# Four tables of tiles, eight result buffers, longer batches of sends and a merged final sum in a routed expert layer

### What does this kernel compute?

```python
x = x + conv_attention(group_norm(x))          # 32 x 16 x 16 x 64, window attention and a 3x3 convolution
t = to_tokens(x)                               # 8192 tokens of 64 channels
t = t + axial_attention(layer_norm(t))         # gated
# the last layer, a mixture of 8 experts, top 2 per token, on layer_norm(t):
logits = flat @ router_w.T
topk_probs, topk_idx = top_k(softmax(logits), 2)
gates = one_hot(topk_idx) weighted by topk_probs / sum(topk_probs)
h = silu(flat @ w1[e].T) * (flat @ w3[e].T)    # hidden size 682
y = h @ w2[e].T
t = t + sum over e of gates[:, e] * y[:, e]
```

### Which lines change?

There are four tables, after three, five, seven and eight chunks, so tiles 0 to 4 need three chunks, 5 to 12 five, 13 to 20 seven, the rest eight. GpSimd sends the first two and a half chunks in pairs as before, the next one and a half in fours, and the last four chunks in sixes (the third piece of each chunk is a four), one piece ahead of each of the scatters 0 to 11. Result buffers and their gate and row numbers go round by eight instead of four; the loop in the program runs over eight tiles a turn. The final sums move into the same block: SyncE waits for all scatters and loads in four parts, VectorE adds in eight parts, and SyncE and ScalarE store. VectorE's routing work beside tiles 0 to 7 gets the fourth table.

```diff
-    return (4, 6, PAIRS)[table]
+    return TABLES[table]                     # TABLES = (3, 5, 7, PAIRS)
+def sure_tiles(table):
+    return 2 * chunks_in_table(table) * PAIR * P // SLOT - EXPERTS + 1
 def table_of(k):
+    return next(t for t in range(len(TABLES)) if k < sure_tiles(t) or t == len(TABLES) - 1)
...
+        OUTS = 8
+        ex_gate = [tmp(f"ex_gate{i}", [P, R]) for i in range(OUTS)]
+        ex_id = [tmp(f"ex_id{i}", [P, R], I32) for i in range(OUTS)]
+        out = [tmp(f"ex_out{i}", [P, R, C]) for i in range(OUTS)]
+        added = [sem(f"ex_added{i}") for i in range(OUTS)]
...
             @block.sync
             def _(eng):
...
+                eng.wait_ge(oc_n, FTILES)
+                all_added(eng)
+                for q in range(QUARTERS):
+                    some = slice(q * QTILES, (q + 1) * QTILES)
+                    for k, into in enumerate((first, second)):
+                        eng.dma_start(into[:, some, :], s.chosen_out[k * TOK:(k + 1) * TOK, :].rearrange("(p t) c -> p t c", p=P)[:, some, :]
+                                      ).then_inc(fin_in[q], 16)
+                for q in range(PARTS_OUT):
+                    eng.wait_ge(sum_n, q + 1)
+                    for j in (2, 3):
+                        store(eng, q, j)
...
-                def send(m, first, last):
+                def send(m, first, last, at_once):
...
-                        eng.wait_ge(sent[m], 16 * 2 * (t + 1))
+                        if (t + 1 - first) % at_once == 0 or t == last - 1:
+                            eng.wait_ge(sent[m], 16 * 2 * (t + 1))
...
-                for m in range(5):
-                    send(m, 0, PAIR)
+                send(0, 0, PAIR, 1)
+                send(1, 0, PAIR, 1)
+                send(2, 0, 4, 1)
+                send(2, 4, PAIR, 2)
+                send(3, 0, PAIR, 2)
                 for k in range(FTILES):
+                    m, piece = 4 + k // 3, k % 3
+                    if m < PAIRS:
+                        send(m, (0, 3, 6)[piece], (3, 6, PAIR)[piece], 3)
                     scatter(k)
-                    if k < 12:
-                        send(5 + k // 4, k % 4 * 2, k % 4 * 2 + 2)
...
-                def keep(k, buf, quarter):
-                    if sym(k) or k >= 4:
-                        eng.wait_ge(added[buf], adds(quarter))
+                def keep(k, ring, eights):
+                    buf, quarter = ring % 4, 2 * eights + ring // 4
+                    if sym(k) or k >= OUTS:
+                        eng.wait_ge(added[ring], adds(eights))
...
+                    if (k, c) == (6, 1):
+                        count_full(3)
+                    if (k, c) == (6, 4):
+                        list_full(3)
+                    if (k, c) == (7, 0):
                         rank_rests()
...
-                    if (k, c) == (7, 1):
-                        keep_table(2)
+                    if (k, c) == (7, 4):
+                        keep_table(3)
...
-def finish(nc, s, out, sem):
+                for q in range(PARTS_OUT):
+                    eng.wait_ge(fin_in[q * QUARTERS // PARTS_OUT], 32)
                     eng.tensor_tensor(first[:, part(q), :], first[:, part(q), :], second[:, part(q), :], ALU.add).then_inc(half_n, 1)
                     eng.wait_ge(half_n, q + 1)
                     eng.tensor_tensor(s.x1[:, part(q), :], s.x1[:, part(q), :], first[:, part(q), :], ALU.add).then_inc(sum_n, 1)
```

More of the change, by code:

```diff
@@ L999, with dispatch_and_experts @@
 RING = 6
+TABLES = (3, 5, 7, PAIRS)
 def chunks_in_table(table):
-    return (4, 6, PAIRS)[table]
+    return TABLES[table]
+def sure_tiles(table):
+    return 2 * chunks_in_table(table) * PAIR * P // SLOT - EXPERTS + 1
 def table_of(k):
-    return 0 if k <= 2 * chunks_in_table(0) * PAIR * P // SLOT - EXPERTS else 1 if k <= 2 * chunks_in_table(1) * PAIR * P // SLOT - EXPERTS else 2
-def dispatch_and_experts(nc, s, a, sem):
+    return next(t for t in range(len(TABLES)) if k < sure_tiles(t) or t == len(TABLES) - 1)
+PARTS_OUT = 8
+def dispatch_and_experts(nc, s, a, out_dram, sem):
     with ExitStack() as own:
@@ L1045, in dispatch_and_experts @@
         added_to, table_f = tmp("rt_added_to", [P, FTILES]), tmp("rt_table_f", [P, FTILES])
-        table = [tmp(f"rt_table{i}", [P, FTILES], I32) for i in range(3)]
-        owner_raw, owner = tmp("rt_owner_raw", [P, FTILES], I32), [tmp(f"rt_owner{i}", [P, FTILES], I32) for i in range(3)]
+        table = [tmp(f"rt_table{i}", [P, FTILES], I32) for i in range(4)]
+        owner_raw, owner = tmp("rt_owner_raw", [P, FTILES], I32), [tmp(f"rt_owner{i}", [P, FTILES], I32) for i in range(4)]
         x = [tmp(f"ex_x{i}", [P, R, C + ROW]) for i in range(4)]
-        ex_gate = [tmp(f"ex_gate{i}", [P, R]) for i in range(4)]
-        ex_id = [tmp(f"ex_id{i}", [P, R], I32) for i in range(4)]
+        OUTS = 8
+        ex_gate = [tmp(f"ex_gate{i}", [P, R]) for i in range(OUTS)]
+        ex_id = [tmp(f"ex_id{i}", [P, R], I32) for i in range(OUTS)]
         xt = [tmp(f"ex_xt{i}", [P, SLOT]) for i in range(2)]
@@ L1055, in dispatch_and_experts @@
         both = tmp("ex_both_halves", [P, R, C])
-        out = [tmp(f"ex_out{i}", [P, R, C]) for i in range(4)]
+        out = [tmp(f"ex_out{i}", [P, R, C]) for i in range(OUTS)]
         H = HCHUNKS * SLOT
@@ L1076, in dispatch_and_experts @@
             sem(f"ex_{n}") for n in ("gate", "x", "xt", "w13", "w2", "h1", "h3", "act", "h", "y", "y_copied", "o", "o_halves", "o_copied"))
-        added = [sem(f"ex_added{i}") for i in range(4)]
+        added = [sem(f"ex_added{i}") for i in range(OUTS)]
         slot_x = s.slot_x[:, :].rearrange("(k p r) c -> k p r c", p=P, r=R)
@@ L1080, in dispatch_and_experts @@
         EARLY = 8
-        ROUNDS = (TOK * 2 // SLOT - 1 - EARLY) // 4
+        ROUNDS = (TOK * 2 // SLOT - 1 - EARLY) // OUTS
         STEPS = 2 * PAIRS
@@ L1084, in dispatch_and_experts @@
         Z = PAIR + 1
-        FIRST = 9
         def home_of_x(m):
@@ L1108, in run @@
             for k in range(EARLY):
-                body(k, k % 4, k // 4)
+                body(k, k % OUTS, k // OUTS)
             if tables is not None:
[L1111 to L1116, removed]
+                eng.wait_ge(tables, 4)
+            with eng.Fori(EARLY // OUTS, EARLY // OUTS + ROUNDS) as i:
+                for u in range(OUTS):
+                    body(OUTS * i + u, u, i)
+            for k in range(EARLY + OUTS * ROUNDS, FTILES):
+                body(k, k % OUTS, k // OUTS)
         def depth(k):
@@ L1130, in before_last, with part, all_added, store @@
             return sym(k) or k < LAST
+        EIGHTH = TILES // PARTS_OUT
+        first, second = (s.xt[:, i * TILES * C:(i + 1) * TILES * C].rearrange("p (t c) -> p t c", c=C) for i in range(2))
+        fin_in = [sem(f"fin_loads{q}") for q in range(QUARTERS)]
+        half_n, sum_n, stored = sem("fin_first_added"), sem("fin_both_added"), sem("fin_stored")
+        out_rows = out_dram.rearrange("b r c e -> b (r c) e").rearrange("b (g j) e -> j b g e", j=4)
+        def part(q):
+            return slice(q * EIGHTH, (q + 1) * EIGHTH)
+        def all_added(eng):
+            for i, landed in enumerate(added):
+                eng.wait_ge(landed, adds(len(range(i, FTILES, len(added)))))
+        def store(eng, q, j):
+            eng.dma_start(out_rows[j][:, part(q), :], s.x1[j * BATCH:(j + 1) * BATCH, part(q), :]).then_inc(stored, 16)
         def adds(n):
@@ L1154, in _ @@
                     eng.dma_start(x[k % 4][:, :, 0:C], src[:, :, 0:C]).then_inc(x_in[k % 4], 16)
+                eng.wait_ge(oc_n, FTILES)
[9 more added lines that the diff above has]
+                        store(eng, q, j)
+                eng.wait_ge(stored, 16 * PARTS_OUT * 4)
             @block.gpsimd
@@ L1193, in scatter @@
                     for j in range(R):
-                        eng.indirect_dma_start(s.chosen_out[:, :], bass.IndirectOffsetOnAxis(ex_id[k % 4][:, j:j + 1].bitcast(U32), 0),
-                                               out[k % 4][:, j, :], None, bounds_check=2 * TOK - 1, oob_is_err=False).then_inc(added[k % 4], 16)
+                        eng.indirect_dma_start(s.chosen_out[:, :], bass.IndirectOffsetOnAxis(ex_id[k % OUTS][:, j:j + 1].bitcast(U32), 0),
+                                               out[k % OUTS][:, j, :], None, bounds_check=2 * TOK - 1, oob_is_err=False).then_inc(added[k % OUTS], 16)
                 eng.wait_ge(s.blank_n, 16)
-                for m in range(5):
-                    send(m, 0, PAIR)
+                send(0, 0, PAIR, 1)
[3 more added lines that the diff above has]
+                send(3, 0, PAIR, 2)
                 for k in range(FTILES):
+                    m, piece = 4 + k // 3, k % 3
+                    if m < PAIRS:
+                        send(m, (0, 3, 6)[piece], (3, 6, PAIR)[piece], 3)
                     scatter(k)
-                    if k < 12:
-                        send(5 + k // 4, k % 4 * 2, k % 4 * 2 + 2)
```

(75 more changed lines are left out.)

### What does the profiler show before the change?

How to read it: one execution, slowest core, us unless ns; L and a number is a source line. 1 busy time by engine, 2 the same in 40 slices (tenths; PEclk the granted TensorE clock), 3 DMA queues, 4 the chain that set the end, 5 groups by cost and what they waited for, 6 DMA issues and landing times. The chain is left out here.

```text
span 1058.1 us, 24131 instructions
## 1 busy us (share of the span) xinstructions
PE 857.7 (81%) x8576; PEld 520.7 (49%) x8576; DVE 600.8 (57%) x1359; ACT 475.7 (45%) x933; POOL 412.2 (39%) x524
## 2 busy tenths in 40 slices
PE   4683999999997899799984187889984999999720
PEld 4453677787776566577763132233321333334410
DVE  1360777778784567368785055755542456555513
ACT  1131666666664344355450054544541455555410
POOL 0000455555553010004455445555555444444550
PEclk9875999999997799999996589999997999999955
DMA  6226000000003960000000211122102111111108
GB/s 179 59 80 112 24 10 10 10 10 7 10 6 112 340 213 2 3 3 19 18 19 19 49 39 45 31 52 52 40 21 58 34 44 43 37 42 43 26 2 238
DMA packets 103175, 57.15 MB, mean 54 GB/s; under 512 B 68005, under 2 KB 97537, under 8 KB 103104
## 3 DMA queue, kind: packets, MB, share of 16 engines
q1 hardware_dynamic: 85568, 45.56, 16.6%
q0 software_dynamic: 9088, 8.55, 2.7%
q10 hardware_dynamic: 8448, 2.10, 0.9%
HBM read 26.02 MB, written 28.97 MB: 52 GB/s over the span
## 5 line engine op out<-in xcount | busy, mean ns | idle before, releaser
L1691 DVE TENSOR_TENSOR norm_T<-norm_T,bank 114x512 f32<-114x512 f32 (+7 forms) x234 | 143.5, 636 | 207.8 <-ACT norm_T L1420 166.4
L1307 PE MATMUL bank<-ex_xt,ex_w 64*114 64x512 f32 (+7 forms) x936 | 218.1, 589 | 37.0 <-DVE norm_T L1691 26.4
L1194 POOL DMA_INDIRECT chosen_out<-ex_out,ex_id x156 | 155.6, 998 | 163.2 <-DVE ex_out L1651 102.2
L1187 POOL DMA_INDIRECT slot_x<-rows,slots x128 | 124.2, 971 | 141.7 <-DMA slot_x<-rows,slots 83.3
L1420 ACT ACTIVATE norm_T<-bank 114x512 f32<-114x512 f32 (+7 forms) x234 | 128.5, 558 | 108.8 <-PE bank L1307 81.4
L1307 PEld LDWEIGHTS bank<-ex_xt,ex_w 64*114 64x114 f32 x936 | 77.6, 179 | 127.8 <-issue 90.5
L462 POOL TENSOR_TENSOR probs<-shifted,win_rden 128x512 f32<-128x512 f32 x64 | 66.7, 1043 | 103.6 <-DVE win_rden L656 97.0
L1317 PE MATMUL bank<-norm_T,ex_w 114*64 114x512 f32 (+7 forms) x468 | 104.6, 584 | 0.0
L1317 PEld LDWEIGHTS bank<-norm_T,ex_w 114*64 114x64 f32 x468 | 31.4, 144 | 70.2 <-issue 58.7
L642 DVE TENSOR_REDUCE win_max<-ps_s 128x8 f32<-128x512 f32 x64 | 43.9, 685 | 36.0 <-PE ps_s L502 36.0
L1413 ACT ACTIVATE norm_T<-bank 128x512 f32<-128x512 f32 (+7 forms) x39 | 21.8, 559 | 84.9 <-PE bank L1317 48.3
(11 more groups left out here) (261 smaller groups left out, 1501.3 us busy)
## 6 DMA issues: line engine op xcount, KB each, us to landing
slot_x<-blank SPq DMA_DIRECT2D x1, 17028.0 KB, 56.3
ex_x<-slot_x SPq DMA_DIRECT2D x39, 132.0 KB
ex_x<-slot_x SPq DMA_DIRECT2D x39, 128.0 KB
w_in<-in_L_ffn_w_dram SPq DMA_DIRECT2D x24, 168.0 KB
chosen_out<-ex_out,ex_id POOLq DMA_INDIRECT x156
wlocal_in<-in_L_conv_w_local_dram SPq DMA_DIRECT2D x2, 1152.0 KB, 7.5
norm_T<-in_x_dram SPq DMA_DIRECT2D x4, 512.0 KB, 8.8
residual<-in_x_dram SPq DMA_DIRECT2D x4, 512.0 KB, 7.5
```

What stands on the lines that cost most here:

```text
L1187: eng.indirect_dma_start(s.slot_x[:, :], bass.IndirectOffsetOnAxis(slot[:, k, tile:tile + 1], 0), rows[m % RING][:, k, t, :], None).then_i ...
L1194: eng.indirect_dma_start(s.chosen_out[:, :], bass.IndirectOffsetOnAxis(ex_id[k % 4][:, j:j + 1].bitcast(U32), 0), out[k % 4][:, j, :], Non ...
L1307: eng.matmul(ps[b][0:HCHUNK, 0:width(k)], w13[par][halves(i), c * HCHUNK:(c + 1) * HCHUNK], xt[par][halves(i), 0:width(k)], start=True, st ...
L1691: eng.tensor_tensor(h[par][:, c, 0:width(k)], act[c % DEEP][:, 0:width(k)], ps_3[c % deep3(k)][0:HCHUNK, 0:width(k)], ALU.mult).then_inc(h ...
```

### How fast was the old version?

| what | value |
|---|---|
| time, median of 3 runs | 1061.86 us (1055.18 to 1063.55) |
| profiled execution: own time / span in the trace | 1059.85 us / 1058.1 us |
| PE busy | 857.7 us (81%) |
| DVE busy | 600.8 us (57%) |
| ACT busy | 475.7 us (45%) |
| POOL (GpSimd) busy | 412.2 us (39%) |

### What did the forecast say?

From 570 to 800 us GpSimd's sends were taken to bound the kernel, then TensorE, then a serial tail. Terms of 47 + 3 + 10 = 60 us gave about 1001 us, range 984 to 1024.

### Faster or slower?

The kernel now needs 2.3% less time.

| | before | changed |
|---|---|---|
| median of 10 runs | 1061.2 us (1055.18 to 1068.71) | 1037.6 us (1032.55 to 1046.85) |
| ratio, 95% interval | | 0.9771 (0.973 to 0.9812) |
| span of the profiled execution | 1058.1 us | 1031.2 us |

The account below looks back on a forecast made before the run.

Parts of the forecast that it names:

- The first tile starts about 34 us earlier with three chunks: Start: TensorE idles 34.97 us until its first tile at 604.54; needing three chunks, not four, it starts near 570.
- Six sends take GpSimd about 9 us in place of 11: Middle, GpSimd's sends: back to back every 1.28 us, six take about 9.1 us instead of 11.2 in pairs.
- Chunk seven lands at 711 us, tile 13 starts at 716 us, then 9.2 us a tile, so tile 17 at 755: Middle: chunk seven lands about 711, just as TensorE reaches tile 13; tile 17 starts near 755 instead of 802.60.
- the term of 47 us: Middle: tile 17 starts near 755 us instead of 802.60, 47 us earlier, the largest part of the 60 us sum.
- The 22 tiles behind tile 17 lose a slow start, perhaps 3 us more: Late stretch: the 22 tiles behind tile 17 lose a slow, cold start, perhaps 3 us more.
- Eight buffers remove VectorE's wait for old scatters: Middle: eight buffers remove the waits of `keep` for a scatter, 4.46 us at 778.50; tiles then run at 9.2 us.
- The tail gives 10 us: Tail: last scatter to first load shrinks from 11.9 to about 3 us, giving 9; halved parts give 1 to 2.
- The strongest way to end slower: six sends in flight crowd out loads and scatters: Middle: landings stretch, tiles 13 and 21 wait again, VectorE late; gains eaten, about 1075 us; chance of slower 0.02.

### Why was the prediction wrong?

The main cause of the shortfall: while GpSimd issues a long run of indirect DMAs without a pause, TensorE's results reach ScalarE and VectorE late, and the change turned runs of at most six, between the first thirteen tiles, into runs of eight and ten. Those tiles took 181.6 us in place of 145.3. With a pause behind every scatter up to tile 32 and all else of the change kept, no activation was over 3 us late (16 were without), the same tiles took 153.7 us, and the kernel took 1007.81 us, 0.9524 of the kernel before (0.9493 to 0.9554), where the change alone gives 1037.6 us and 0.9771. So 28 of the 36 us are these late hand-overs; where the other 8 come from was not tested. Some of it lies at tile 5, which took 17.0 us even with all pauses, in place of 11.4 before; TensorE waited 3.5 us there for the tile's load.

- *The first tile starts about 34 us earlier with three chunks.* Nearly right: 28.3 us, at 576.3 us in place of 604.5. It now waits for attention's last matmuls on TensorE, not for chunks.
- *Six sends take GpSimd about 9 us in place of 11.* Right on GpSimd: six follow each other 1.26 us apart, and there is one wait. But what this does to the other engines was not in the sum.
- *Chunk seven lands at 711 us, tile 13 starts at 716 us, then 9.2 us a tile, so tile 17 at 755.* This is the step that failed, the term of 47 us: tile 13 came at 757.9 and tile 17 at 796.8, 5.8 us earlier than before. The tile times were taken over from a trace in which GpSimd paused after every pair of sends, and the change takes those pauses away. The landing was put too early as well: the load of tile 13, which waits for chunk seven, went out at 722.35 us. With all pauses it went out at 727.75, tile 13 came at 731.2 and TensorE waited 1.5 us for it, so without late hand-overs too the 716 would have been missed by 15 us. The late tiles run at 9.46 us in both traces, not 9.2, but only with runs of four between them.
- *The 22 tiles behind tile 17 lose a slow start, perhaps 3 us more.* Too small, and this hid a part of the miss: from tile 17 to tile 18 the kernel before took 21.9 us, the changed one 9.46, and to the last scatter 1.8 us were lost again, so this gave 10.6 us.
- *Eight buffers remove VectorE's wait for old scatters.* Right: at tile 10 `keep`, its copy of gates and row numbers, follows the operation before it without a wait for a scatter. It also lets scatters pile up: with pairs of sends put back, or a pause ahead of the sends alone, GpSimd was five tiles behind when the sends ended, issued twenty scatters in one run, and one tile took 31.7 or 28.9 us. Those two kernels, at 1043.14 and 1035.23 us, gained next to nothing on the changed one.
- *The tail gives 10 us.* Right: from the last scatter to the end 23.8 us in place of 34.2.
- *The strongest way to end slower: six sends in flight crowd out loads and scatters.* It looked at the right lines for the wrong reason. With six in flight, but a pause ahead of them, no hand-over was over 3 us late until the sends were through. And runs of twelve made of scatters alone, in a stretch with no sends, took the kernel to 1097.71 us; eight of every twelve being empty made it 1116.96.

The trace before held a sign of this that was passed over. Behind the last DMA of its one run of twelve scatters, 798.9 to 814.0 us, three activations start together, up to 7.5 us late, and TensorE had stood idle for 7.27 us:

```profile
813.06 0.98 POOL L1194 DMA_INDIRECT chosen_out<-ex_out,ex_id  x1 [0.30 <-issue]
...
816.34 1.57 ACT L1420 ACTIVATE norm_T<-bank 114x512 f32<-114x512 f32 x3 [7.89 <-remote]
...
817.80 2.06 PE L1307 MATMUL bank<-ex_xt,ex_w 64*114 64x512 f32 x4 [7.27 <-DVE norm_T L1691]
```

This is the tile of 21.9 us. The prediction put that gap down to a cold start and the wait for a tile.

Open: whether the matmuls themselves end late or only the word of it arrives late. TensorE's matmul starts go on 0.43 us apart for a few matmuls while their readers wait, but the ends are modelled, so the traces can't tell. No run parted GpSimd's writing of the DMAs from the handling of their packets.

### What carries over to other kernels?

A pause that an engine spends on a wait may be holding something else together: before taking it away, look at how long the run of back-to-back issues becomes, and what the other engines do in the longest run that the old trace already has. Where GpSimd feeds indirect DMAs beside a pipeline of TensorE, ScalarE and VectorE, try cutting its runs with a wait for the landing; here waits of about 1.5 to 2.7 us each, on an engine with slack, took the changed kernel from 1037.6 to 1007.81 us. More buffers let a backlog grow, and here the backlog was worked off as one long run.

### What did the runs show of the hardware?

Among the full tiles lateness grows with the length of the run: up to 3.3 us in runs of six, 8.6 in runs of eight and ten, 11.0 in runs of twelve, 15.4 in one of twenty. Length is not all of it: in the last, small tiles, whose scatters follow each other closely, up to 4.1 us were seen beside runs of four. In the kernel before the lateness ended some 2 us after the last issue: behind the run of 798.9 to 814.0 us the next activation went at 816.3. The stall costs twice, since TensorE's granted clock was at 0.50, its 1.2 GHz level, behind it (736 to 742 us in the changed kernel).

The Trainium skill names an interference the other way round: by "DMA: Bandwidth & Descriptors", SWDGE vs HWDGE vs iDMA, GpSimd writes its descriptors into rings in SBUF, and VectorE in its 2-port mode locks it out of them. No run here shows that: within its runs GpSimd kept its 1.3 us per DMA. What the runs show is TensorE's side, late while GpSimd issues, even where no rows move.
